# Opening on the own x block by quarters, and the last two head pairs taken half by half, in a fused attention and expert layer on eight cores

## The chip, the cores and the metric

The kernel runs on the eight cores of one Trainium2 chip. Each core takes 1024 of the 8192 rows of x, with the 512 rows ahead of them as a halo, and works alone: there is no exchange between the cores. The time is the device time of the slowest core, in microseconds (us).

## The reference, cut to what matters

```python
# attention, 32 heads of 64, window 512; x is 8192 x 2048
q, k, v = x @ Wq, x @ Wk, x @ Wv
scores = q_block @ [k_previous_block, k_block].T * 64 ** -0.5      # blocks of 512 rows
scores = scores + bias[head, distance]; masked where distance < 0 or >= 512
m = max(scores.max(-1), sink[head])
p = exp(scores - m) / (sum(exp(scores - m)) + exp(sink[head] - m))
x1 = layernorm(x + (p @ v) @ Wo)
# feed-forward: a dense matrix, and 8 experts of rank 16 of which a row takes 2
x2 = layernorm(x1 + x1 @ weight.T + sum of (x1 @ A_e.T * w_e) @ B_e.T * 2)
```

## The kernel before

**Tiles.** x lies transposed in SBUF as three blocks of 512 rows, `XT[0]` to `XT[2]`: block 0 is the halo, blocks 1 and 2 are the core's own rows. Each block comes in four quarters of 4 of the 16 slices of the inner dimension (512 KB each as bf16). Heads are taken in 16 pairs. The weights of a pair (`WK`, `WQ`, 2048 columns each, 512 KB) and of two pairs (`WV`, 1 MB) are double buffered. A projection unit is 16 matmuls of 512 columns, or 32 of 256: `k_group(pr, blk)` makes the keys of a pair for one block, `q_group(pr, n)` the queries of own half n (0 or 1), `v_group(g, tile)` the values of two tiles of 128 rows. Half 0 needs the keys and values of blocks 0 and 1, half 1 those of blocks 1 and 2.

**Stages.** The opening makes the first projections, then come 64 windows of attention, then the rest of the product with Wo, then the feed-forward. A window m takes two steps u = 2m and 2m+1; a step is 128 query rows of a pair, for both heads hh. A pair has two halves of four steps, that is four windows, and the pairs run in order 0 to 15, half 0 ahead of half 1: windows 60 to 63 are pair 15. In this text window m is counted from its first scores matmul (line 447).

**A window.** TensorE does the scores of both steps (L447), then projection units as filler; VectorE adds the bias and takes the minimum (L462), ScalarE takes the exponent (L492), VectorE normalises (L504). The probabilities are transposed by the DMA queue of SyncE (L510) or by TensorE (L516), and then copied out of PSUM by VectorE (L532) or ScalarE (L530). `by_dma(u, hh)` decides: for 8 <= u < 104 one of the four tiles of a window goes by TensorE, up to u = 119 two do, from u = 120 (pair 15) all four. One window (DMA) or half a window later `pv` multiplies with the values (L542) and ScalarE copies the result to `AT`.

**Filler.** `Feed` holds a queue of units. A window runs out the unit that is live, takes one more ahead of its transposes (`feed.begin(1 if with_pv else 3)`) and one more at its end (`feed.begin(0)`). `window_work(pr)` adds the units of a pair. The last ones are four Wo units of 15 matmuls (`EARLY`) in pair 15; the four of `LATER` and all other Wo units of the first 512 rows (16 matmuls of 512 columns each, L562) are added only when `pv(15, 0)` has been issued, in window 62. Wo on rows of half 0 needs half 0 of all 16 pairs. Sums with the residual are kept in `held_adds` until the end of a window (L588, L594).

**Halo tables.** For half 0 the bias lies in four tables `TB`, two per head, that ScalarE makes from `BI` (L338): `new_tables(pr+1, 0)` and `(pr+1, 1)` in the two windows of half 1 of the pair before, `next_tables` in the first window of half 0. For half 1 the bias is read from `BI` itself. At the start of a pair ScalarE copies the sink beside the scores (L489).

**Opening.** GpSimd issues the loads in this order: wk of pair 0, quarter 0 of x block 0, wk of pair 1, then wv in quarters between the quarters 1 to 3 of block 0, wq of pair 0, block 1, block 2, wq of pair 1, wv of the next pairs. `in_turn` interleaves four matmuls of each unit: first keys of pairs 0 and 1 and four value tiles on block 0, then queries and keys on block 1.

**Tail.** `load_wo(1)` and `(2)` are issued in the second window of pair 14, half 1 (window 59), `load_wo(3)` with window 62.

Of the kernel before, what the change touches and what calls it, by code (L numbers as in the profile page):

```python
# [16 lines left out]
NPAIR = 16  # L17
NI = 16
# [93 lines left out]
def build_program(nc):  # L112
# [125 lines left out]
    load_wk(0, 2048)  # L238
    load_x(0, (0,))
    regs = {}  # L240

    def fill_zero(g):
# [10 lines left out]
                                      allow_small_or_imprecise_dtypes=True), mark=True)  # L253
    load_wk(1, 2048)
    load_wv0(0)
    for q in range(1, 4):
        load_x(0, (q,))
        load_wv0(q)
    load_wq(0, 2048)
    load_x(1)  # L260
    load_x(2)
    load_wq(1, 2048)
    load_wv(1)
# [78 lines left out]
    def new_tables(pr, c):  # L342
        used = [ttr_tok.get((8 * pr - 6 + c, hh)) for hh in range(2)]
        halo_table(pr, c, 0, 512 - 128 * c, True, used)
        halo_table(pr, c, 512 - 128 * c, 640, False, used)

    def next_tables(pr):
        for c in (2, 3):
            used = [ttr_tok[8 * pr + c - 2, hh] for hh in range(2)]
# [72 lines left out]
    def v_single(tile):  # L422
        k, bank = next_bank()
        for i in range(NI):
            tok = put("T", lambda t, i=i: t.matmul(
                bank_ap(bank, [1, 256]), b(XT[0] + i * 512 + tile * 128, [1, 128]),
                b(WV[0] + i * 256, [1, 256]), start=(i == 0), stop=(i == NI - 1)),
                after=[wv_tok[0][i // 2], x_tok[0][i // 4], bank_free[k]], mark=(i == NI - 1))
# [5 lines left out]
    steps = [(pr, n, c) for pr in range(NPAIR) for n in range(2) for c in range(4)]  # L434
# [46 lines left out]
    slot_user = {}  # L481

    def exponent(u, hh):
# [4 lines left out]
        if n == 0 and c == 0:  # L488
# [9 lines left out]
    def normalise(u):  # L498
# [3 lines left out]
        for hh in range(2):  # L502
# [4 lines left out]
            if by_dma(u, hh):  # L507
                pr, n, c = steps[u]
                pt_tok[u, hh] = tr_tok[u, hh] = put("Y", lambda y, hh=hh, pb=pb, n=n, c=c:
                    y.dma_start_transpose(out=b(PT[n][hh] + c * 640, [128, 5], [1, 128]),  # L510
                                          in_=b(pb, [1, 640])),
                    after=[norm_tok[u, hh], pv_last.get((pr - 1, n))], dma=True)
# [9 lines left out]
    pt_tok = {}  # L522

    def unload(u, hh):
        pr, n, c = steps[u]
        dst = b(PT[n][hh] + c * 640, [1, 640])
        src = p(psT, 0, [1, 640])
        after = [tr_tok[u, hh], pv_last.get((pr - 1, n))]
        if pr == 15 and c % 2:
# [5 lines left out]
    def pv(pr, n):  # L535
        g = pr // 2
        u = pr * 8 + n * 4
        ready = [pt_tok[u + c, hh] for c in range(4) for hh in range(2)]
        for kb in (3, 4, 2, 5, 1, 6, 0, 7):
            c0, c1 = max(0, kb - 4), min(3, kb)  # L540
            for hh in range(2):
# [468 lines left out]
```

How the kernel before makes its waits and increments, by code:

```python
            def run(eng):  # L70
                for fn, waits, signal in items:
                    for s, v in waits:
                        eng.wait_ge(sems[s], v)
                    ins = fn(eng)
                    if signal is not None:
                        ins.then_inc(sems[signal[0]], signal[1])
# [870 lines left out]
    def finish_all(y):  # L947
        ins = None
        for s in DMA_RING["Y"]:
            if plan.value[s]:
                ins = y.wait_ge(sems[s], plan.value[s])
        return ins
```

## Time and profile before

| | us |
|---|---|
| median of 3 runs | 874.34 |
| the three runs | 873.76, 874.34, 876.27 |
| profiled execution, span of its slowest core (core 2) | 876.8 |
| spans of its other seven cores | 868.7 to 871.9 |
| TensorE busy on core 2 | 814.2 |
| first window starts (core 2) | 58.74 |
| window 60 (pair 15) starts | 591.05 |
| last `pv` starts | 646.60 |

The profile is one execution. It lists for each engine the instructions in order with start and length in us, and in brackets the idle time ahead of them with what ended it. A matmul's length reaches into the next one's start, so distances are taken from start to start.

### The profile page before, as it was taken

The page shows a single profiled execution, that of the slowest core. Times are in us where ns is not written, and L with a number is a line of the kernel's source. Part 1 is how long each engine was busy: PE and PEld are TensorE (multiplying, and loading weights), DVE is VectorE, ACT ScalarE, POOL GpSimd, SP SyncE. Part 2 cuts the span into 40 slices and gives each one's busy share as a digit, 9 for nine tenths or more (in the row PEclk, how much of TensorE's full clock was granted, in tenths as well). Part 3 has the DMA queues.
Part 4 walks back from the last instruction along what each step waited for, and adds up shares of the span by engine and source line. Part 5 has one row for each costly group of instructions (what it writes and reads, how often), then busy time and mean ns, then how long its engine had stood idle before and what let it go on. Part 6 is the DMA issues. An engine that isn't in the chain of part 4 may idle for free.

```text
span 876.8 us, 17337 instructions; the slowest of 8 cores (868.7 to 876.8 us)
## 1 busy us (share of the span) xinstructions
PE 814.2 (93%) x5556; PEld 462.1 (53%) x5637; DVE 492.1 (56%) x1276; ACT 453.1 (52%) x993; POOL 123.9 (14%) x233
## 2 busy tenths in 40 slices
PE   3599999979999999999999999998799999998995
PEld 1345565656656647656556566563344445454443
DVE  2026666646666666666666666656565436546443
ACT  2145676746767667676777676765400512134101
POOL 7001302302122031030130114002000000000000
PEclk9889999999999999999999999999799999999998
DMA  9999999797697697797898869739939465003212
GB/s 125 161 168 146 90 137 140 84 141 112 86 173 115 88 158 93 129 151 97 129 114 130 139 130 175 118 74 166 191 84 220 106 121 97 1 1 145 96 49 96
DMA packets 150857, 104.72 MB, mean 119 GB/s; under 512 B 115024, under 2 KB 138576, under 8 KB 149232
## 3 DMA queue, kind: packets, MB, share of 16 engines
q0 software_dynamic: 32544, 53.52, 41.0%
q1 hardware_dynamic: 118224, 50.08, 33.0%
q8 instruction: 47, 0.77, 0.4%
q14 instruction: 42, 0.34, 0.2%
HBM read 117.53 MB, written 8.49 MB: 144 GB/s over the span
## 4 chain that ended last, share of the span: by engine, by line
PE 80%; DMA 6%; DVE 4%; issue 4%; ACT 3%; POOL 1%; SPq 1%; DVEq 0%; ACTq 0%; POOLq 0%
PE psS L379 11%; PE psS L681 10%; PE psS L410 9%; PE psP L410 8%; PE psS L562 8%; PE psP L392 8%; PE psP L379 6%; PE psS L447 5%; PE psT L542 4%; DMA sb<-xt 4%; PE psT L516 4%; PE psS L392 3%; PE psP L562 2%; DMA sb<-sb 2%; ACT sb L492 1%
## 5 line engine op out<-in xcount | busy, mean ns | idle before, releaser
L462 DVE CUSTOM_DVE_ANT_0 sb<-psS,sb 128x640 f32<-128x640 f32 x256 | 218.7, 882 | 170.5 <-PE psS L447 141.4
L492 ACT ACTIVATE sb<-sb 128x641 bf16<-128x641 f32 x256 | 212.3, 830 | 114.9 <-DVE sb L462 107.5
L379 PE MATMUL psS<-sb 128*128 128x512 bf16 x480 | 115.6, 383 | 3.0 <-DMA sb<-wk 1.5
L681 PE MATMUL psS<-sb 128*128 128x512 bf16 (+1 forms) x437 | 98.3, 375 | 0.6
L504 DVE TENSOR_SCALAR sb<-sb 128x640 bf16<-128x640 bf16 x256 | 88.8, 388 | 14.1 <-DVE sb L500 0.5
L410 PE MATMUL psP<-sb 128*128 128x256 bf16 x736 | 86.9, 273 | 0.1
L562 PE MATMUL psS<-sb 128*128 128x512 bf16 x376 | 86.4, 379 | 0.5
L410 PE MATMUL psS<-sb 128*128 128x256 bf16 x736 | 85.4, 273 | 0.0
L392 PE MATMUL psP<-sb 128*128 128x512 bf16 x347 | 81.1, 379 | 2.1 <-issue 1.4
L338 ACT ACTIVATE sb<-sb 128x512 f32<-128x512 f32 (+2 forms) x192 | 76.2, 470 | 6.4 <-DMA sb<-gscr 6.4
L379 PE MATMUL psP<-sb 128*128 128x512 bf16 x257 | 64.7, 387 | 15.2 <-DMA sb<-xt 14.7
L588 DVE TENSOR_TENSOR sb<-psS,sb 128x512 f32<-128x512 f32 (+1 forms) x56 | 38.2, 683 | 70.3 <-PE psS L689 32.8
L410 PEld LDWEIGHTS psS<-sb 128*128 128x128 bf16 x736 | 71.6, 98 | 11.5
L410 PEld LDWEIGHTS psP<-sb 128*128 128x128 bf16 x736 | 69.7, 98 | 14.2 <-issue 6.5
L379 PEld LDWEIGHTS psS<-sb 128*128 128x128 bf16 x496 | 47.7, 99 | 52.7 <-issue 4.7
L532 DVE COPY sb<-psT 128x640 bf16<-128x640 bf16 x84 | 41.1, 489 | 52.4 <-PE psT L516 52.4
L681 PEld LDWEIGHTS psS<-sb 128*128 128x128 bf16 x448 | 43.2, 98 | 48.2
L198 POOL DMA_DIRECT2D sb<-wk x58 | 31.3, 570 | 223.4 <-PE psS L379 166.7
L562 PEld LDWEIGHTS psS<-sb 128*128 128x128 bf16 x386 | 37.0, 98 | 41.6
L392 PEld LDWEIGHTS psP<-sb 128*128 128x128 bf16 x368 | 34.0, 98 | 43.6 <-issue 6.1
L602 ACT ACTIVATE sb<-sb 128x1 f32<-128x1 f32 x16 | 4.7, 292 | 101.1 <-DVE sb L600 101.1
L516 PE MATMUL psT<-sb 128*128 128x128 bf16 x460 | 41.0, 220 | 11.5 <-DVE sb L504 8.8
(111 smaller groups left out, 816.8 us busy)
## 6 DMA issues: line engine op xcount, KB each, us to landing
sb<-gscr SPq DMA_DIRECT2D x32, 320.0 KB, 9.4
sb<-wt POOLq DMA_DIRECT2D x4, 2048.0 KB, 14.8
sb<-wv POOLq DMA_DIRECT2D x56, 128.0 KB, 7.8
sb<-wk POOLq DMA_DIRECT2D x56, 128.0 KB, 9.9
sb<-wq POOLq DMA_DIRECT2D x56, 128.0 KB, 10.1
y<-sb SPq DMA_DIRECT2D x14, 512.0 KB, 3.3
sb<-xt POOLq DMA_DIRECT2D x12, 512.0 KB, 39.7
sb<-wo POOLq DMA_DIRECT2D x12, 512.0 KB, 23.1
```

What stands on the lines that cost most here:

```text
L338: tok = put("S", lambda e, dst=dst, src=src, fn=fn, bias=bias: e.activation(dst, src, fn, bias=bias), after=after + [bias_tok[pr, hh], t_f ...
L379: tok = put("T", lambda t, i=i: t.matmul(bank_ap(bank, [1, 512]), b(WK[pr % 2] + i * 128, [1, 128]), b(XT[blk] + i * 512, [1, 512]), start ...
L392: tok = put("T", lambda t, i=i: t.matmul(bank_ap(bank, [1, 512]), b(WQ[pr % 2] + i * 128, [1, 128]), b(XT[blk + 1] + i * 512, [1, 512]), s ...
L410: tok = put("T", lambda t, i=i, half=half, blk=blk, part=part: t.matmul(p(tens, off + 256 * half, [1, 256]), b(XT[blk] + i * 512 + part * ...
L447: tok = put("T", lambda t, hh=hh, base=base, c0=c0, w=w, tile=tile: t.matmul(p(psS[hh], base + c0, [1, w]), b(QT[pr % 2] + tile * 128, [1, ...
L462: tok = put("V", lambda v: v.tensor_tensor_reduce(out=f(SX[hh], [1, 640]), in0=p(psS[hh], T1 if c % 2 else T0, [1, 640]), in1=f(table, [1, ...
L492: e_tok[u, hh] = put("S", lambda s: s.activation(b(pslot(u, hh), [1, 641]), f(SX[hh], [1, 641]), ACT.Exp, bias=f(st + 4 * hh + 2, [1, 1]), ...
L504: norm_tok[u, hh] = put("V", lambda v, hh=hh, pb=pb: v.tensor_scalar_mul(b(pb, [1, 640]), b(pb, [1, 640]), f(st + 12 + 2 * hh, [1, 1])), a ...
L516: tr_tok[u, hh] = put("T", lambda t, k=k: t.transpose(p(psT, k * 128, [1, 128]), b(pslot(u, hh) + k * 128, [1, 128]), b(IDB, [1, 128])), a ...
L532: tok = put("V", lambda v: v.tensor_copy(dst, src), after=after, mark=True)
L562: return put("T", lambda e: e.matmul(bank_ap(bank, [1, 512]), b(AT + i * 1024 + t * 128, [1, 128]), b(WO[oc] + i * 512, [1, 512]), start=f ...
L681: put("T", lambda e, i=i: e.matmul(bank_ap(bank, [1, w]), b(AT + i * 1024 + t * 128, [1, 128]), b(WT[oc] + i * 512 + c0, [1, w]), start=(i ...
```

## The change

The opening loads quarter by quarter what belongs together: a quarter of x block 1 and the quarters of wk, wq and wv of pair 0 that go with it; then block 2; then wk and wq of pair 1; the halo block 0 last but for the next wv. Its first interleaved group is keys and queries of pair 0 and value tiles 4 to 7 on block 1, its second keys and queries on block 2 and tiles 8 to 11. So pair 0 takes half 1 first, then half 0. The projections on the halo and those of pair 1 become filler of windows 0 to 3.

The list `halves` sets the order of halves: (0,1), (0,0), then pairs 1 to 13 as before, then (14,0), (15,0), (14,1), (15,1). `place` finds the step of a half; `later` says which half of a pair comes last. The buffers `PT` alternate by half in this order. Transposes by DMA end at u = 115 in place of 119. Both tables of a pair are made in one window ahead of (1,0) and of (15,0). The sink is copied at the start of each half.

`dense_work` lists all filler at once: 120 projection units, then two Wo units of 15 matmuls (`BEGUN`), then the others of the first 512 rows. The loads of Wo and of the residual move with it (`tail_loads`): `load_wo(1)` to (14,0), `load_wo(2)` to (15,0), `load_wo(3)` to (14,1).

```diff
-    load_wk(0, 2048)
-    load_x(0, (0,))
+    def load_opening(q):
+        load_x(1, (q,))
+        for dst, src, tok in ((WK[0], wk_in, wk_tok), (WQ[0], wq_in, wq_tok)):
+            tok.setdefault(0, []).append(load_cast(
+                dst + 512 * q, src, 0, NI * 128, 512, c0=512 * q))
+        load_wv0(q)
+
+    load_opening(0)
...
+    for q in range(1, 4):
+        load_opening(q)
+    load_x(2)
     load_wk(1, 2048)
...
     load_wq(1, 2048)
+    load_x(0)
     load_wv(1)
...
-    steps = [(pr, n, c) for pr in range(NPAIR) for n in range(2) for c in range(4)]
+    halves = [(0, 1), (0, 0)] + [(pr, n) for pr in range(1, NPAIR - 2) for n in range(2)] + [
+        (NPAIR - 2, 0), (NPAIR - 1, 0), (NPAIR - 2, 1), (NPAIR - 1, 1)]
+    steps = [(pr, n, c) for pr, n in halves for c in range(4)]
+    place = {step: u for u, step in enumerate(steps)}
+    later = {pr: n for pr, n in halves}
...
-        return 4 <= u < 120
+        return 4 <= u < 116
...
-        if n == 0 and c == 0:
+        if c == 0:
...
-    feed.add(lambda k: in_turn(k_group(0, 0), k_group(1, 0), *(v_single(t) for t in range(4))))
+    feed.add(lambda k: in_turn(k_group(0, 1), q_group(0, 0), *(v_single(t) for t in range(4, 8))))
+    feed.add(lambda k: in_turn(k_group(0, 2), q_group(0, 1), *(v_single(t) for t in range(8, 12))))
     feed.drain()
-    for c in range(2):
-        new_tables(0, c)
-    feed.add(lambda k: in_turn(q_group(0, 0, 5), k_group(0, 1, 6), k_group(1, 1, 0)))
-    feed.drain()
...
+        k_unit(1, 1)
+        k_unit(1, 2)
+        q_unit(1, 0)
+        k_unit(0, 0)
+        v_units(0, (0, 2))
+        k_unit(1, 0)
+        q_unit(1, 1)
...
+        for t, oc in BEGUN:
+            wo_unit(t, oc, 0, NI - 1)
+        for oc in range(4):
+            for t in range(4):
+                if (t, oc) not in BEGUN:
+                    wo_unit(t, oc)
...
+        if (pr, n, c) == (14, 0, 2):
+            load_wo(1, [wk_done[15], wv_done[7]])
+        if (pr, n, c) == (15, 0, 0):
+            load_wo(2, [wq_done[15], wk_done[15], wv_done[7]])
+        if (pr, n, c) == (15, 0, 2):
+            load_r(1, "G", [wk_done[14], wq_done[14]])
...
-            load_bias(1, x_tok[2][3])
+            load_bias(1, x_tok[0][3])
...
+        elif following in ((1, 0, 0), (15, 0, 0)):
+            for k in range(2):
+                new_tables(pr + 1, k)
```

**The opening on TensorE.** Ahead of the first scores, the end of the first interleaved group and most of the second; L379 is keys, L392 queries, L425 value tiles (after: L382, L395, L428). Before:

```order
L379 MATMUL psP<-sb 128x512 x4
L379 MATMUL psS<-sb 128x512 x4
L425 MATMUL psS<-sb 128x256 x16
L392 MATMUL psS<-sb 128x512 x4
L379 MATMUL psS<-sb 128x512 x4
L379 MATMUL psP<-sb 128x512 x4
```

Now:

```order
L382 MATMUL psP<-sb 128x512 x4
L395 MATMUL psS<-sb 128x512 x4
L428 MATMUL psS<-sb 128x256 x16
L382 MATMUL psS<-sb 128x512 x4
L395 MATMUL psP<-sb 128x512 x4
L428 MATMUL psS<-sb 128x256 x16
```

A quarter of the second group is the work of 16 matmuls of 512 columns in place of 12, so the opening holds 16 more of these.

**The tail on TensorE.** Window 62, from its filler to its `pv`, and what stands behind it; L562 is Wo, L516 the transposes, L542 `pv`, L447 the scores (after: L572, L525, L552, L455). Before:

```order
L562 MATMUL psP<-sb 128x512 x15
L516 MATMUL psT<-sb 128x128 x20
L542 MATMUL psT<-sb 64x512 x4
L542 MATMUL psT<-sb 64x384 x4
L542 MATMUL psT<-sb 64x256 x4
L542 MATMUL psT<-sb 64x128 x4
```

Now:

```order
L572 MATMUL psP<-sb 128x512 x13
L572 MATMUL psS<-sb 128x512 x4
L525 MATMUL psT<-sb 128x128 x5
L572 MATMUL psS<-sb 128x512 x4
L525 MATMUL psT<-sb 128x128 x5
L572 MATMUL psS<-sb 128x512 x4
L525 MATMUL psT<-sb 128x128 x5
L572 MATMUL psS<-sb 128x512 x4
L525 MATMUL psT<-sb 128x128 x5
L552 MATMUL psT<-sb 64x512 x4
```

A whole Wo unit stands between the transposes, where none stood.

**The tables on ScalarE.** Window 57, after its four exponents; L338 makes tables, L418 and L385 copy projections out of PSUM, L399 queries, L551 the result of `pv` (after: L341, L421, L388, L402, L561). Before:

```order
L492 ACTIVATE sb<-sb 128x641 x4
L385 ACTIVATE sb<-psP 128x512
L385 ACTIVATE sb<-psS 128x512
L551 ACTIVATE sb<-psT 128x512
```

Now:

```order
L501 ACTIVATE sb<-sb 128x641 x4
L402 ACTIVATE sb<-psP 128x4x128
L341 ACTIVATE sb<-sb 128x512 x2
L341 ACTIVATE sb<-sb 128x128 x2
L341 ACTIVATE sb<-sb 128x384 x2
L341 ACTIVATE sb<-sb 128x256 x2
L402 ACTIVATE sb<-psS 128x4x128
L561 ACTIVATE sb<-psT 128x512
```

Eight table operations now stand ahead of the copy that frees the PSUM bank of the next scores.

## Rows read from the trace of the kernel before

**Rows 1.** The page: span, busy time (share) and instructions; granted clock in 40 slices.

```profile
span 876.8 us, 17337 instructions; the slowest of 8 cores (868.7 to 876.8 us)
...
PE 814.2 (93%) x5556; PEld 462.1 (53%) x5637; DVE 492.1 (56%) x1276; ACT 453.1 (52%) x993; POOL 123.9 (14%) x233
...
PEclk9889999999999999999999999999799999999998
```

**Rows 2.** Timeline of TensorE in the opening: start, length, line, shapes, [idle before <-releaser].

```profile
34.27 3.53 PE L425 MATMUL psS<-sb 128*128 128x256 bf16 x16 [2.11 <-DMA sb<-wv]
45.32 1.44 PE L392 MATMUL psS<-sb 128*128 128x512 bf16 x3 [7.53 <-DMA sb<-xt]
46.98 1.91 PE L379 MATMUL psS<-sb 128*128 128x512 bf16 x4 [0.22 <-issue]
...
57.74 1.03 PE L379 MATMUL psP<-sb 128*128 128x512 bf16 x4
58.74 0.72 PE L447 MATMUL psS<-sb 64*128 64x384 bf16 x8
```

**Rows 3.** Three single loads of GpSimd: issue time ("8.3 to 8.3"), then time to landing.

```profile
L198 POOL DMA_DIRECT2D sb<-wq x1: 599/599/599, 8.3 to 8.3; - x1
...
DMA to landing us min/median/max: 31.1/31.1/31.1
```

```profile
L198 POOL DMA_DIRECT2D sb<-xt x1: 627/627/627, 9.8 to 9.8; - x1
...
DMA to landing us min/median/max: 41.0/41.0/41.0
```

```profile
L198 POOL DMA_DIRECT2D sb<-xt x1: 671/671/671, 12.4 to 12.4; - x1
...
DMA to landing us min/median/max: 54.1/54.1/54.1
```

**Rows 4.** Timeline of TensorE, windows 57 to 63 and what follows; L447 opens a window.

```profile
563.25 0.72 PE L447 MATMUL psS<-sb 64*128 64x384 bf16 x8
...
572.73 0.72 PE L447 MATMUL psS<-sb 64*128 64x384 bf16 x8
...
591.05 0.72 PE L447 MATMUL psS<-sb 64*128 64x384 bf16 x8
...
602.07 0.72 PE L447 MATMUL psS<-sb 64*128 64x384 bf16 x8
...
611.79 0.44 PE L516 MATMUL psT<-sb 128*128 128x128 bf16 x5 [0.30 <-ACT sb L530]
613.17 1.28 PE L542 MATMUL psT<-sb 128*64 128x512 bf16 x16 [0.94 <-ACT sb L530]
614.38 0.72 PE L447 MATMUL psS<-sb 64*128 64x384 bf16 x8
...
628.26 1.25 PE L447 MATMUL psS<-sb 64*128 64x384 bf16 x8
...
646.60 1.28 PE L542 MATMUL psT<-sb 128*64 128x512 bf16 x16
...
655.38 20.88 PE L562 MATMUL psS<-sb 128*128 128x512 bf16 x94
```

**Rows 5.** Timeline of ScalarE: a copy in window 57, tables in window 58.

```profile
568.79 0.57 ACT L385 ACTIVATE sb<-psP 128x512 bf16<-128x512 f32 x1
...
578.75 1.72 ACT L338 ACTIVATE sb<-sb 128x512 f32<-128x512 f32 x4
```

**Rows 6.** Costliest groups by line and shape: busy us, mean ns, idle before and its releasers.

```profile
L462 DVE CUSTOM_DVE_ANT_0 sb<-psS,sb 128x640 f32<-128x640 f32 x256 | 218.7, 882 | 170.5 <-PE psS L447 141.4 <-ACT sb L492 22.6 <-ACT sb L489 6.6
```

**Rows 7.** The page, part 6: queue, count, KB each, median us from issue to landing.

```profile
sb<-wk POOLq DMA_DIRECT2D x56, 128.0 KB, 9.9
```

**Rows 8.** Transposes by DMA issued from 170 to 190 us: who waited, time to landing.

```profile
  PE psT L542: 4.3, 1
...
DMA to landing us min/median/max: 4.0/9.5/17.7
```

More of the change, by code:

```diff
@@ L342, in new_tables @@
     def new_tables(pr, c):
-        used = [ttr_tok.get((8 * pr - 6 + c, hh)) for hh in range(2)]
+        used = [ttr_tok.get((place.get((pr - 1, 0, c + 2)), hh)) for hh in range(2)]
         halo_table(pr, c, 0, 512 - 128 * c, True, used)
@@ L348, in next_tables @@
         for c in (2, 3):
-            used = [ttr_tok[8 * pr + c - 2, hh] for hh in range(2)]
+            used = [ttr_tok[place[pr, 0, c - 2], hh] for hh in range(2)]
             halo_table(pr, c, 512 - 128 * c, 768 - 128 * c, False, used)
@@ L425, in v_single @@
             tok = put("T", lambda t, i=i: t.matmul(
-                bank_ap(bank, [1, 256]), b(XT[0] + i * 512 + tile * 128, [1, 128]),
+                bank_ap(bank, [1, 256]), b(XT[tile // 4] + i * 512 + tile % 4 * 128, [1, 128]),
                 b(WV[0] + i * 256, [1, 256]), start=(i == 0), stop=(i == NI - 1)),
-                after=[wv_tok[0][i // 2], x_tok[0][i // 4], bank_free[k]], mark=(i == NI - 1))
+                after=[wv_tok[0][i // 2], x_tok[tile // 4][i // 4], bank_free[k]],
+                mark=(i == NI - 1))
             yield 256
@@ L524, in unload @@
     def unload(u, hh):
-        pr, n, c = steps[u]
-        dst = b(PT[n][hh] + c * 640, [1, 640])
+        c, half = u % 4, u // 4
+        dst = b(PT[half % 2][hh] + c * 640, [1, 640])
         src = p(psT, 0, [1, 640])
-        after = [tr_tok[u, hh], pv_last.get((pr - 1, n))]
-        if pr == 15 and c % 2:
+        after = [tr_tok[u, hh], pv_half.get(half - 2)]
+        if u >= 116 and c % 2:
             tok = put("S", lambda s: s.activation(dst, src, ACT.Copy), after=after, mark=True)
@@ L536, in pv @@
         g = pr // 2
-        u = pr * 8 + n * 4
+        u = place[pr, n, 0]
+        pt = PT[u // 4 % 2]
         ready = [pt_tok[u + c, hh] for c in range(4) for hh in range(2)]
@@ L798, in pv_due, with tail_loads @@
             pv(pr, n)
[L799 to L807 removed]
+    def tail_loads(pr, n, c):
+        if (pr, n, c) == (14, 0, 2):
[4 more added lines that the diff above has]
+            load_r(1, "G", [wk_done[14], wq_done[14]])
+        if (pr, n, c) == (14, 1, 0):
+            load_r(2, "G", [wv_done[7]])
+            load_r(3, "G", [wk_done[15], wq_done[15]])
+            load_wo(3, [wk_done[15], wq_done[15], wv_done[7]])
     U = len(steps) - 2
[L810 removed]
+    dense_work()
     feed.begin(0)
@@ L847, in build_program @@
             next_tables(pr)
-        if n == 1 and pr + 1 < NPAIR:
+        following = steps[u + 2] if u < U else None
+        if pr == 0 and n == 1:
+            new_tables(0, c // 2)
+        elif n == 1 and pr + 1 < NPAIR - 1:
             new_tables(pr + 1, c // 2)
+        elif following in ((1, 0, 0), (15, 0, 0)):
+            for k in range(2):
+                new_tables(pr + 1, k)
         turns = [(w, hh) for w in (u, u + 1) for hh in range(2) if not by_dma(w, hh)]
```

96 lines of the change are left out of this document (36 added, 60 removed).

## The prediction

> **What bounds the kernel now.** I read the page first: TensorE is busy 814.2 of 876.8 us, and its granted clock falls in slices 1 and 2 and in slice 28 (614 to 636 us) [rows 1]. No other engine is above 56%. A gain can thus only come from time in which TensorE stands or runs slowly, and the clock names two places. The timeline shows both. In the opening TensorE waits 2.11 us for a load at 34.27 and 7.53 us at 45.32, and the first window begins at 58.74 [rows 2]. In the tail window 62 takes 628.26 - 614.38 = 13.88 us with one unit of filler (and a low clock at its end), against 11.02 and 12.31 for windows 60 and 61 with two units [rows 4]. Between the two the windows are full. The number of matmuls is the same before and after, so what counts is when they are done. I measure the change from start of window 0 to the last `pv`, and by the Wo matmuls left behind it.
>
> One full-clock matmul of 512 columns costs 20.88 / 96 = 0.217 us (94 of the 96 that stand there are recorded) [rows 4]; a unit of 16 is 3.47 us.
>
> **The opening.** Loads land in the order of their issue, so I place the new ones by cumulated bytes. Before, 4.0 MB are in when the last wv quarter lands and L425 goes on at 34.27 [rows 2], 4.5 MB at 8.3 + 31.1 = 39.4 (wq), 5.0 MB at 45.3 (first quarter of block 1, [rows 2]), 6.0 MB at 9.8 + 41.0 = 50.8, 8.5 MB at 12.4 + 54.1 = 66.5 [rows 3]. After, the first interleaved group needs the same 4.0 MB (x block 1, wk, wq, wv of pair 0) and has the same work, so it ends as before, near 37.8 (45.32 less 7.53 idle). The four quarters of block 2 are next: 39.4, 45.3, about 48, 50.8. Each brings 3.47 us of work. The first is done at half clock: four matmuls took 1.91 us at 46.98 against 1.03 at 57.74 [rows 2], so it takes up to 6.9 us and ends near 46.3. Three at full clock give 56.7. The scores then wait for the copies of the last value tiles, 0.3 us. So **window 0 starts at 57.0** where it started at 58.74, with 16 more matmuls done. Bounds: if the clock is full from 45.3 on and nothing else intervenes, 45.3 + 3 x 3.47 = 55.7; if the second quarter is slow too, 60.
>
> wk and wq of pair 0 now come as eight pieces of 128 KB and not as two of 512 KB. I count nothing for it, since sixteen busy DMA engines have other pieces queued behind; the bound on the other side is the windows' own weights, which come as eight such pieces together and take 9.9 us in the median to land [rows 7], where 1 MB in the opening takes 6.2 (below): 3.7 us. A rule of the Trainium skill speaks against this part: DMA: Bandwidth & Descriptors, section Bandwidth, wants 1 MB and more per DMA, and measured 138 GB/s with 64 KB and 341 with 1 MB. By the first figure the 1.05 MB take an estimated 7.6 us, by the second 3.1, so that the change would give 4.5 us back and end at 873.5. No row here shows single pieces on an idle queue.
>
> **Windows 0 to 3.** Their filler changes by name and not by size. wk and wq of pair 1 are needed at 58 and 67, and lie at 6.5 and 7.0 MB, in at 54 and 57 by the 3.1 us per 0.5 MB between 6.0 and 8.5 MB [rows 3]. The halo is in at 66.5 + 3.1 = 69.6; its first user, a unit of window 1, reaches its last quarter after 72. The bias load of pair 1, held on SyncE's queue by that token, leaves 3 us later, with window 3 as its user. No cost. The queue of GpSimd gets six more issues, all ahead of need.
>
> **Sinks.** The copy at the start of each half 1 is new. VectorE waited 6.6 us for 32 of them [rows 6], 0.4 us per half. In windows with one transpose on TensorE VectorE has slack and it costs nothing; in those with two or four I take 0.3 us, near the upper end of 0 to 0.4, since transposes wait for VectorE there: (13,1) once, and in the tail below.
>
> **Tables.** ScalarE's eight table operations stand together in window 57, twice 1.72 us [rows 5]. They start after the copy at 568.79 + 0.48, end at 572.7, and the copy behind them (0.6) ends at 573.3, where the next scores began at 572.73 [rows 4, 5]. These scores need that bank: 0.6 us. In window 3 another bank is used, so little.
>
> **The tail.** From the start of window 57 to the last `pv`: before 646.60 - 563.25 = 83.35 us [rows 4]. After, windows 58 to 63 all have four transposes on TensorE, where before 60 to 63 had. Such a window is set by a chain, not by its filler: transposes wait for VectorE, and share one PSUM bank. Prices: 11.02 without `pv` (window 60, with sink), 12.31 with (window 61, no sink), the difference between having and lacking a sink 0.3. Windows 57 to 62 are then 9.48 + 0.6, 11.02, 12.31, 12.6, 10.73, 12.6. Window 63: its last transposes start 611.79 - 602.07 = 9.72 in [rows 4], end 0.3 later, then 48 matmuls of filler at 0.217 give 10.4: 20.45. The sum is 89.8 us, **6.5 longer**. But more is done: before, 125 Wo matmuls stand ahead of the last `pv`, after 174 (2 x 15 and 9 x 16). The 49 are **10.6 us** less behind it, where TensorE is dense in both. What hides there: the late loads are issued at `pv` and lose 10.6 us of cover, but their first user comes 82 matmuls plus a unit (21 us) after, and six free PSUM banks stand behind that.
>
> **Sum.** (57.0 - 58.74) + 0.3 + 6.5 - 10.6 = -5.5; with about 0.2 for window 3, **-5.3 us**. Of this the opening is 1.7 + 3.5 = 5.2 and the tail hardly anything: filling window 62's hole (6 us) is paid back by two more windows with four transposes and by the `pv` behind them. Against the profiled span this is 876.8 - 5.3 = 871.5. That execution has on core 2 one late transpose that others lack [rows 8]; the runs' median is 874.34, so 869.0.
>
> **Rivals.** *Slow clock over two quarters.* If window 0 starts at 60 the sum is -2.3: 872.0. For it: the clock had been low from before 45.32 to past 46.98 [rows 2]. Against it: the wait ahead is 1.6 us in place of 7.5.
>
> *Both ends better.* If the restart is at full clock (55.7) and the Wo filler under the transposes shortens the chain, by 0.3 us in each of six windows: -8.4, 866.0. Against it: the waits are on VectorE and ScalarE.
>
> *Slower: late transposes.* The loads of Wo (8 x 512 KB) now start in window 56 or 57, when the last transposes by DMA of (14,0) are issued, and `pv` of (14,0) in window 59 waits for these. It has 25 us. Transposes landed within 17.7 us at worst, and that one cost a wait of 4.3 us and a slow restart [rows 8]. If they queued behind all 4 MB and the residual of tile 1 behind them reached VectorE late too, a stall of 9 us follows: 878. It decides from 25 us of landing. The skill's page on DMA (Queues, rings and completion order) says each DMA engine takes turns between rings by packet, so that a transpose is not behind the whole of another ring; the 17.7 us do not contradict it.
>
> *Small pieces.* If the eight pieces cost the 3.7 us of the bound above, block 2 comes that much later, window 0 starts at 60.7, and the sum is -1.6: 872.7. This is also where the skill's rule on small DMAs points. For it: the stretch to 50.8 us is paced by loads. Against it: the 9.9 us were measured beside transposes and bias loads.
>
> **How the numbers follow.** Forecast (867 to 871) 0.56, slow clock 0.15, small pieces 0.12, better 0.10, slower 0.07. What a measurement of this kernel can tell from no change is 0.3%, 2.6 us: under 871.7 is faster. About half of the slow-clock case and a quarter of the small-pieces case lie there: faster 0.56 + 0.10 + 0.07 + 0.03 = 0.76, same 0.17, slower 0.07. The range 865.5 to 873.0 leaves out the slower case and the far ends of small pieces and better.
>
> **What would show it.** First scores at 56 to 58; the second group's value matmuls at half clock only until about 46. Windows 58 to 63 as in the list; no clock drop in slice 28; 82 Wo matmuls of the first rows behind the last `pv`, which starts near 652 on a core with a late transpose as core 2 has it (563.25 - 1.7 + 0.3 + 89.8), and 6 us sooner on one without. Wrong if `pv` of window 59 waits for a DMA, if an add (L588 before) waits for a residual, or if windows with four transposes cost other than 11 to 12.6.

## The result, and the profile after

The change makes the kernel slower: 886.12 us (median of 4 runs, 884.65 to 886.82) against 874.05 for the kernel before (4 runs, 873.57 to 876.27). The ratio is 1.0125, with a 95% interval of 1.0103 to 1.0146. The prediction had 869.0 and a range up to 873.0, so it is wrong by 17 us and by its sign. Some executions run with the cores of one or both dies at a lowered clock and take longer; all medians, ranges and ratios here leave these out.

From the page of the profiled execution, the lines that answer to [rows 1]:

```profile
span 885.3 us, 17554 instructions; the slowest of 8 cores (877.5 to 885.3 us)
...
PE 824.4 (93%) x5657; PEld 463.0 (52%) x5657; DVE 491.9 (56%) x1274; ACT 458.9 (52%) x1031; POOL 124.8 (14%) x239
...
PEclk9689999999999999999999999997999999999998
```

The granted clock still dips in two places, counting slices from 0: in the opening (slices 1 and 2) and in slice 27 (597 to 620 us), where it was slice 28 before. TensorE's busy time rose by 10 us with the same work. How much of that is matmuls at half clock this page doesn't tell, since it has 5657 of them recorded against 5556 before. Both dips have a wait ahead of them.

**The opening.** Timeline of TensorE on core 1, the slowest, where [rows 2] stood before (start, length, line, shapes, [idle before <-releaser]):

```profile
36.30 1.87 PE L382 MATMUL psP<-sb 128*128 128x512 bf16 x4 [2.65 <-DMA sb<-wk]
39.88 1.86 PE L395 MATMUL psS<-sb 128*128 128x512 bf16 x4 [1.72 <-DMA sb<-wq]
42.83 3.57 PE L428 MATMUL psS<-sb 128*128 128x256 bf16 x16 [1.08 <-DMA sb<-wv]
46.20 1.21 PE L382 MATMUL psS<-sb 128*128 128x512 bf16 x4
...
52.05 1.02 PE L382 MATMUL psS<-sb 128*128 128x512 bf16 x4 [2.03 <-DMA sb<-xt]
...
64.23 0.33 PE L455 MATMUL psS<-sb 64*128 64x384 bf16 x1
```

The last wv quarter releases its matmuls at 42.83; before, the load that completed the same 4 MB released them at 34.27 [rows 2]. The last two quarters of the first group no longer wait for x but for the 128 KB pieces of wk and wq. Everything behind them is late too: the second group starts at 46.20 and still has to wait for its second quarter at 52.05, and the first scores come at 64.23. On the eight cores they come at 60.9 to 64.2, 62.0 in the mean; before it was 57.6 to 59.7, 58.6 in the mean; the forecast was 57.0.

**The tail.** Timeline of TensorE on the same core, where [rows 4] stood: the starts of windows 57, 58 and 59, the last transposes of window 59, its `pv`, window 60 and the last `pv`.

```profile
565.17 0.72 PE L455 MATMUL psS<-sb 64*128 64x384 bf16 x8
...
575.16 0.72 PE L455 MATMUL psS<-sb 64*128 64x384 bf16 x8 [0.45 <-ACT sb L402]
...
586.29 0.72 PE L455 MATMUL psS<-sb 64*128 64x384 bf16 x8
...
596.00 0.44 PE L525 MATMUL psT<-sb 128*128 128x128 bf16 x5
606.67 2.35 PE L552 MATMUL psT<-sb 128*64 128x512 bf16 x16 [10.23 <-DMA sb<-sb]
608.95 1.10 PE L455 MATMUL psS<-sb 64*128 64x384 bf16 x8
...
665.33 1.28 PE L552 MATMUL psT<-sb 128*64 128x512 bf16 x16
```

The `pv` of window 59 waits 10.23 us for a DMA, runs at half clock (2.35 us against 1.28), and window 59 takes 22.66 us where 12.31 were expected. All eight cores have this wait: it is 10.1 us on core 3, 4.7 and 5.3 on cores 0 and 5. The DMA is a transpose. The two that `pv` needs, on core 1, each with its issue time and its time to landing:

```profile
L519 SPq DMA_TRANSPOSE sb<-sb x1: 1434/1434/1434, 570.8 to 570.8; - x1
...
DMA to landing us min/median/max: 21.1/21.1/21.1
```

```profile
L519 SPq DMA_TRANSPOSE sb<-sb x1: 4416/4416/4416, 572.5 to 572.5; - x1
...
who waited for it (us, times):
  PE psT L552: 10.2, 1
...
DMA to landing us min/median/max: 33.9/33.9/33.9
```

And what GpSimd's queue issued at that time, from its timeline:

```profile
564.91 0.53 POOL L198 DMA_DIRECT2D sb<-wo  x1 [30.68 <-PE psT L525]
565.69 1.58 POOL L198 DMA_DIRECT2D sb<-wo  x3 [0.25 <-issue]
569.40 2.12 POOL L198 DMA_DIRECT2D sb<-wo  x4 [2.13 <-PE psP L395]
574.13 0.53 POOL L753 DMA_DIRECT2D sb<-xr  x1 [2.60 <-PE psS L395]
```

Of the eight loads of Wo (4 MB, issued from 564.9 to 571.0) all but the last left ahead of the first transpose, and all ahead of the second, which was issued at 572.5. The second one landed at 606.4, after all of Wo (by 595.7), after the residual issued at 574.13 (24.4 us to landing, 598.5) and after the one issued at 585.93 (18.5 us, 604.4). The clock in the stall, from the busy time by stretches (the stretch and its length in us, then the busy time of PE, PEld, DVE, ACT and POOL, then the granted clock, the busy share of the DMA engines, and the GB/s that they moved):

```profile
595.00:600.00 5.00, 1.36 (x10) 0.49 (x7) 0.00 (x0) 1.90 (x3) 2.66 (x5) 0.95 1.04 373
600.00:605.00 5.00, 0.00 (x0) 0.00 (x0) 0.00 (x0) 0.00 (x0) 0.00 (x0) 0.50 0.98 199
```

TensorE stands from 596.4, and its clock is at the lower of its two levels (0.50 of full) from about 600.

So there are two losses, one at each end, and the windows themselves are as forecast: windows 57 and 58 on this core take 9.99 and 11.13 us, where the list of the prediction has 10.08 and 11.02.

### The profile page after: what moved, and what is told of

Same layout as the page of the kernel before. It is cut to its first block, busy times and chain, and to the rows that moved or that the text cites. A ratio compares the mean times of both kernels' runs of the same rounds, so it can differ in the third digit from the quotient of the medians.

```text
span 885.3 us, 17554 instructions; the slowest of 8 cores (877.5 to 885.3 us)
## 1 busy us (share of the span) xinstructions
PE 824.4 (93%) x5657; PEld 463.0 (52%) x5657; DVE 491.9 (56%) x1274; ACT 458.9 (52%) x1031; POOL 124.8 (14%) x239
## 2 busy tenths in 40 slices
DMA packets 149034, 104.07 MB, mean 118 GB/s; under 512 B 112432, under 2 KB 137008, under 8 KB 147408
## 4 chain that ended last, share of the span: by engine, by line
PE 78%; DMA 8%; DVE 4%; ACT 4%; issue 3%; POOL 1%; DVEq 0%; ACTq 0%; SPq 0%; POOLq 0%
PE psP L382 10%; PE psS L691 9%; PE psS L413 8%; PE psS L572 8%; PE psP L413 7%; PE psS L395 7%; PE psS L382 6%; PE psS L455 5%; DMA sb<-xt 5%; PE psT L552 4%; DMA sb<-sb 4%; PE psP L395 4%; PE psT L525 3%; PE psP L572 2%; ACT sb L501 2%
## 5 line engine op out<-in xcount | busy, mean ns | idle before, releaser
L382 PE MATMUL psP<-sb 128*128 128x512 bf16 x480 | 114.2, 384 | 14.9 <-DMA sb<-wk 14.9
L513 DVE TENSOR_SCALAR sb<-sb 128x640 bf16<-128x640 bf16 x256 | 89.5, 391 | 14.1 <-DVE sb L509 0.5
L395 PE MATMUL psS<-sb 128*128 128x512 bf16 x352 | 86.2, 386 | 5.3 <-DMA sb<-wq 5.3
L572 PE MATMUL psS<-sb 128*128 128x512 bf16 x385 | 87.5, 379 | 0.0
L413 PE MATMUL psS<-sb 128*128 128x256 bf16 x704 | 82.7, 273 | 0.0
L413 PE MATMUL psP<-sb 128*128 128x256 bf16 x704 | 81.0, 273 | 0.0
L382 PEld LDWEIGHTS psP<-sb 128*128 128x128 bf16 x480 | 43.7, 98 | 68.1 <-issue 24.4
L341 ACT ACTIVATE sb<-sb 128x512 f32<-128x512 f32 (+2 forms) x192 | 76.0, 470 | 0.0
L413 PEld LDWEIGHTS psP<-sb 128*128 128x128 bf16 x704 | 67.0, 98 | 13.3 <-issue 5.8
L413 PEld LDWEIGHTS psS<-sb 128*128 128x128 bf16 x704 | 68.1, 98 | 9.5 <-issue 0.2
L382 PE MATMUL psS<-sb 128*128 128x512 bf16 x288 | 67.4, 380 | 2.2 <-DMA sb<-xt 2.0
L691 PEld LDWEIGHTS psS<-sb 128*128 128x128 bf16 x448 | 43.2, 98 | 46.7
L572 PEld LDWEIGHTS psS<-sb 128*128 128x128 bf16 x385 | 36.8, 98 | 40.8
L395 PEld LDWEIGHTS psS<-sb 128*128 128x128 bf16 x352 | 33.6, 99 | 43.3 <-issue 9.0
L552 PE MATMUL psT<-sb 128*64 128x256 bf16 (+3 forms) x512 | 41.9, 307 | 12.2 <-DMA sb<-sb 10.2
L525 PE MATMUL psT<-sb 128*128 128x128 bf16 x480 | 42.3, 218 | 11.2 <-DVE sb L513 10.0
```

What stands on the lines that cost most here:

```text
L341: tok = put("S", lambda e, dst=dst, src=src, fn=fn, bias=bias: e.activation(dst, src, fn, bias=bias), after=after + [bias_tok[pr, hh], t_f ...
L382: tok = put("T", lambda t, i=i: t.matmul(bank_ap(bank, [1, 512]), b(WK[pr % 2] + i * 128, [1, 128]), b(XT[blk] + i * 512, [1, 512]), start ...
L395: tok = put("T", lambda t, i=i: t.matmul(bank_ap(bank, [1, 512]), b(WQ[pr % 2] + i * 128, [1, 128]), b(XT[blk + 1] + i * 512, [1, 512]), s ...
L413: tok = put("T", lambda t, i=i, half=half, blk=blk, part=part: t.matmul(p(tens, off + 256 * half, [1, 256]), b(XT[blk] + i * 512 + part * ...
L513: norm_tok[u, hh] = put("V", lambda v, hh=hh, pb=pb: v.tensor_scalar_mul(b(pb, [1, 640]), b(pb, [1, 640]), f(st + 12 + 2 * hh, [1, 1])), a ...
L525: tr_tok[u, hh] = put("T", lambda t, k=k: t.transpose(p(psT, k * 128, [1, 128]), b(pslot(u, hh) + k * 128, [1, 128]), b(IDB, [1, 128])), a ...
```

## The experiments

Theory: each end has its own fault. In the opening it is the placing of small loads between large ones, in the tail it is Wo's loads that are issued ahead of the last transposes by DMA. Rivals: the number of pieces (wherever they stand), the new order of work in the opening as such, TensorE's transposes in windows 58 and 59, and the volume of Wo rather than its packets. The kernel before, run beside these, took 872.9 us beside the whole loads, its own loads cut up, Wo held back and both mended, and 874.8 beside the other four. The changed kernel's 886.1 comes from a third set of runs, in which the kernel before took 874.05. So a difference to 886.1 carries a doubt of about 1 us; against the kernel before that ran beside it, the changed kernel is 12.1 us longer.

### Whole loads of wk and wq in the opening

```diff
-        for dst, src, tok in ((WK[0], wk_in, wk_tok), (WQ[0], wq_in, wq_tok)):
-            tok.setdefault(0, []).append(load_cast(
-                dst + 512 * q, src, 0, NI * 128, 512, c0=512 * q))
+        if q == 0:
+            load_wk(0, 2048)
+            load_wq(0, 2048)
```

> The changed kernel with wk and wq of pair 0 loaded as one DMA of 512 KB each, both right behind the first quarter of x block 1, in place of eight of 128 KB; nothing else differs. Small pieces: the 8 us by which the changed kernel's first 4 MB landed late go away, the first scores start near 57 and not 61 to 64, and the time falls by 5 to 7 us, to 879 to 881. Rival, the order of the blocks or the wait for the bias table holds the loads back, not their size: the first scores stay beyond 61 and the time stays at 886 within 1.5. The tail stays as it is: window 59 waits 5 to 10 us for a DMA under both.

Measured: 879.7 us, ratio 1.0082 (1.0062 to 1.0102), 6.4 us less than the changed kernel (6.8 us over the kernel before, in place of 12.1). First scores at 54.5 to 56.4 us, 55.5 in the mean: 6.5 us sooner than in the changed kernel and 3.1 sooner than in the kernel before. TensorE on core 1, the first quarter of the second group and the scores:

```profile
39.76 1.02 PE L382 MATMUL psS<-sb 128*128 128x512 bf16 x4 [0.84 <-DMA sb<-xt]
...
56.04 0.33 PE L455 MATMUL psS<-sb 64*128 64x384 bf16 x1
```

The second group begins 6.4 us sooner than at 46.20, and when it was forecast (39.76 against 39.4), so the idea of the opening is sound. The stall of the tail stays (window 59 is 17.0 to 22.9 us).

### The same pieces in the kernel before

```diff
-    load_wk(0, 2048)
+    load_wk(0, 512)
...
-    load_wq(0, 2048)
+    load_wq(0, 512)
```

> The kernel before with wk and wq of pair 0 as four DMAs of 128 KB each, at the places where the whole ones were issued; nothing else differs. Small pieces cost by their number: 8 pieces cost 8 us in the changed kernel, the 4 of wk and 4 of wq here should land the first quarter of block 1 some 6 to 8 us later, the second group starts at 51 to 53 and not 45, and the time is 880 to 882. Rival, size alone costs nothing: 874 within 1.5, and then the cost in the changed kernel comes from the pieces standing singly between large ones.

Measured: 873.9 us, ratio 1.0007 (0.9988 to 1.0026). First scores at 56.7 to 59.3, 57.7 in the mean, no later than without the edit (58.6). On core 4 the four pieces of wk landed at 4.8, 6.8, 9.6 and 10.7 us and those of wq at 39.8, 40.4, 41.1 and 41.7. The second four, with other loads ahead of them on the queue, land 0.6 us apart. So eight small loads as such, in two rows of four, cost nothing here.

### The pieces in a row in the changed kernel

```diff
-        for dst, src, tok in ((WK[0], wk_in, wk_tok), (WQ[0], wq_in, wq_tok)):
-            tok.setdefault(0, []).append(load_cast(
-                dst + 512 * q, src, 0, NI * 128, 512, c0=512 * q))
+        if q == 0:
+            load_wk(0, 512)
+            load_wq(0, 512)
```

> The changed kernel, but the eight loads of 128 KB of wk and wq of pair 0 are issued one right behind the other, after the first quarter of x block 1, and not two at a time between loads of 512 KB. In the changed kernel (886) the first scores started at 61.3 to 64.2 us; with two whole loads of 512 KB (879.7) at 56.0. Theory: a small piece is dear only when it stands between large ones on the queue, because it is short of data for the sixteen DMA engines while the large one beside it fills them; eight pieces in a row land 0.6 us apart, as in the kernel before with its two loads cut up. Then first scores at 56 to 57.5 and a time of 880 (879 to 881.5). Rival: each piece costs about a microsecond wherever it stands in this opening: first scores above 61 and 884 to 886.

Measured: 885.0 us (882.6 to 888.6), ratio 1.0121 (1.0084 to 1.0158). By its time the theory fell, but the trace shows two things in it. Four of the cores start their scores at 55.2 to 55.7, as with whole loads; the other four at 58.3 to 60.7. The mean is 57.5, so that 4.5 of the 6.5 us are won by the place alone. TensorE on core 4, one of the late ones:

```profile
43.76 1.86 PE L382 MATMUL psS<-sb 128*128 128x512 bf16 x4 [2.84 <-DMA sb<-xt]
...
50.13 1.03 PE L382 MATMUL psS<-sb 128*128 128x512 bf16 x4
...
60.65 0.33 PE L455 MATMUL psS<-sb 64*128 64x384 bf16 x1
```

The first quarter of block 2 landed at 43.6 us here, and at 42.5 to 43.9 on the other late cores; on the early ones it was in at 39.6 to 41.0, as with whole loads (39.6), and in the changed kernel at 45.8 (core 1). Behind that quarter TensorE has no wait, only the 13.9 us of its four quarters, of which on core 4 the first runs at half clock: the forecast's rival of the slow clock, here worth 3 us. So the place of the pieces holds most of the loss; that four cores still get their data 3 us late, and four do not, isn't explained. The stretch from 16 to 28 us shows what the place does, here on core 2 of the kernel before, core 1 of the changed one, core 1 with whole loads and core 4 with the pieces in a row (columns as above):

```profile
16.00:28.00 12.00, 10.46 (x54) 6.02 (x56) 2.00 (x4) 2.60 (x3) 1.96 (x4) 1.00 1.06 175
16.00:28.00 12.00, 6.84 (x34) 3.29 (x31) 2.02 (x4) 2.54 (x3) 5.03 (x10) 0.86 1.06 132
16.00:28.00 12.00, 10.60 (x52) 5.61 (x52) 2.00 (x4) 3.30 (x4) 1.87 (x4) 1.00 1.05 170
16.00:28.00 12.00, 8.34 (x43) 4.47 (x41) 2.40 (x10) 3.63 (x4) 5.45 (x10) 1.00 1.05 161
```

With the pieces scattered the DMA engines are nearly as busy as in the others (0.96 to 1.06 on the eight cores, 1.05 to 1.07 before), but they move less: 107 to 134 GB/s on the eight cores, where it is 161 to 175 before, 166 to 178 with whole loads and 159 to 174 in a row. So taken together they don't stand idle for want of data, as the theory had it; why they move less in the same busy time is open. The rest of the time is the tail: the stall was longer on the late cores (window 59 took 29.2 us on core 3, 22.9 to 23.4 on the other late ones, 14.1 to 17.5 on the early ones). A kernel with this stall cannot show 5 us of the opening in its time; the first scores can.

### Wo behind the last transposes

```diff
-        if (pr, n, c) == (14, 0, 2):
-            load_wo(1, [wk_done[15], wv_done[7]])
         if (pr, n, c) == (15, 0, 0):
-            load_wo(2, [wq_done[15], wk_done[15], wv_done[7]])
+            load_wo(1, [wk_done[15], wv_done[7], pt_tok[114, 1], pt_tok[115, 1]])
         if (pr, n, c) == (15, 0, 2):
             load_r(1, "G", [wk_done[14], wq_done[14]])
+            load_wo(2, [wq_done[15], wk_done[15], wv_done[7]])
```

> The changed kernel with the loads of Wo blocks 1 and 2 held until the last two transposes by DMA (steps 114 and 115) have landed: block 1 issued in window 58 behind a wait on them, block 2 behind the residual of tile 1. Theory, the transposes are starved by the Wo loads in flight: they land within 10 us in place of 21 and 34, the multiplication with the values in window 59 doesn't wait, window 59 takes 12.3 us in place of 17 to 23, and the time falls by 9 to 11 us, to 875 to 877. Rival, the transposes are late by themselves or by the residual loads: the wait stays over 4 us and the time over 882.

Measured: 876.0 us, ratio 1.0038 (1.0016 to 1.0061), 10.1 us less than the changed kernel (3.1 us over the kernel before, in place of 12.1). TensorE on core 3, windows 58, 59, the `pv` of window 59, and window 60:

```profile
571.22 0.72 PE L455 MATMUL psS<-sb 64*128 64x384 bf16 x8 [0.45 <-ACT sb L402]
582.39 0.72 PE L455 MATMUL psS<-sb 64*128 64x384 bf16 x8
593.49 1.28 PE L552 MATMUL psT<-sb 128*64 128x512 bf16 x16 [0.95 <-ACT sb L539]
594.70 0.72 PE L455 MATMUL psS<-sb 64*128 64x384 bf16 x8
```

The stall is gone: windows 58 and 59 take 11.2 and 12.3 us on every core. The first scores are as late as in the changed kernel (59.6 to 62.8).

### Both ends mended

The two edits together (whole loads, and Wo behind the transposes).

> Both of the other two edits together: whole loads of wk and wq of pair 0, and Wo blocks 1 and 2 behind the last transposes by DMA. If these two are all that separated the forecast from the result, the time is the forecast's, 869 (867 to 872), 0.5 to 0.8% under the kernel before, with first scores near 57 and windows 58 to 63 of 11 to 12.6 us. Rival, a third cost hides behind them (the halo block last, the tables in one window, the later cover of the late loads): 873 or more.

Measured: 869.9 us (869.1 to 870.0), ratio 0.9965 (0.9953 to 0.9977). This version beats both kernels, by 3.0 us the one before and by 16 us the changed one. GpSimd's timeline and the two last transposes on core 0:

```profile
566.28 2.12 POOL L198 DMA_DIRECT2D sb<-wo  x4 [41.04 <-DMA sb<-sb]
```

```profile
L519 SPq DMA_TRANSPOSE sb<-sb x2: 1199/1200/1201, 561.4 to 563.1; - x2
...
DMA to landing us min/median/max: 2.6/2.6/2.6
```

A transpose that took 33.9 us beside Wo takes 2.6 without it, and the loads of Wo, which leave 0.6 us after it has landed, still come in time. From 886.1 the two edits give 6.4 and 10.1 us apart and 16.2 together; against the kernel before that ran beside each it is 5.2 and 9.0 apart and 15.1 together. Either way the two faults add up to within 1 us, and they are most of the 17 us that the forecast missed. They are not all: the forecast was 5.3 us less than the kernel before, and the mended kernel is 3.0 less than the one that ran beside it (0.35%, where 0.5 to 0.8% was expected).

### Wo in small pieces

```diff
-            load_wo(1, [wk_done[15], wv_done[7]])
+            load_wo(1, [wk_done[15], wv_done[7]], width=512)
...
-            load_wo(2, [wq_done[15], wk_done[15], wv_done[7]])
+            load_wo(2, [wq_done[15], wk_done[15], wv_done[7]], width=512)
```

> The changed kernel, but Wo of the second and third 512 columns comes in 32 pieces of 128 KB and not in 8 of 512 KB, at the same places in the program. The bytes are the same; a row of a piece is 1 KB in SBUF (2 KB in DRAM) and not 4 KB (8 KB). Theory of the turns: the DMA engines take a packet from each queue in turn, so a transpose of some 700 packets under 512 B waits in each turn for one packet of Wo, and the wait grows with that packet; with packets of a quarter of the size the last two transposes before pv of window 59 land after at most half of the 21 to 34 us, the stall of 4.7 to 10.8 us falls below 3, window 59 takes 12 to 15 us and the time is 876 to 880. Rival, volume: the transposes wait for the 4 MB whatever their packets are: landing over 20 us, window 59 above 17 us, 885 to 887. A third thing that can happen: GpSimd takes longer to issue 32 loads than 8, which alone would delay the residual of tile 1.

Measured: 875.6 us, ratio 1.0009 (0.9998 to 1.0019). Core 6, the timeline of GpSimd, the last transpose, and TensorE at the `pv` of window 59:

```profile
564.92 16.52 POOL L198 DMA_DIRECT2D sb<-wo  x31 [0.24 <-issue]
```

```profile
L519 SPq DMA_TRANSPOSE sb<-sb x1: 1572/1572/1572, 571.8 to 571.8; - x1
...
DMA to landing us min/median/max: 13.3/13.3/13.3
```

```profile
596.61 1.28 PE L552 MATMUL psT<-sb 128*64 128x512 bf16 x16 [0.95 <-ACT sb L539]
```

The same bytes from the same place no longer stall anything: window 59 is 12.3 us on all cores. That agrees with the theory of turns by packet. The view of the changed kernel's DMAs counts 160 transposes, and of packets:

```profile
DMA packets 149034, 104.07 MB, mean 118 GB/s; under 512 B 112432, under 2 KB 137008, under 8 KB 147408
```

If the 112,432 short packets are mostly theirs, that is some 700 a transpose, 44 for each of 16 engines. No run shows that a packet of this count is what an engine takes in a turn; if it is, and each of the 44 lets one row of a 512 KB piece by (4 KB; at the 170 to 190 GB/s of those stretches 0.36 us on one engine), a transpose takes an estimated 16 us beside such loads, and the second of two 32: measured 21.1 and 33.9. With rows of 1 KB it would be a quarter of that, and 13.3 is more. But the edit has a second effect: 32 issues take 17 us (564.1 to 581.2) where 8 took 6.6 (564.9 to 571.5), so that at 571.8 only about 13 of the 32 pieces stood on the queue. The run shows that volume alone isn't the cause; it doesn't part packet size from the depth of the queue.

### The last transposes by TensorE

```diff
-        return 4 <= u < 116
+        return 4 <= u < 112
```

> The changed kernel, but the transposes by DMA end four steps earlier (at step 111 in place of 115), so that TensorE transposes all tiles of windows 56 and 57 and pv of window 59 waits for no DMA. The loads of Wo stay where they are. If the late transposes are the whole of the tail's loss, the stall of 4.7 to 10.8 us goes and the two windows get 1.5 to 2 us longer each (four transposes in place of two: 11 to 12.3 against 9.1 to 10): 877 to 880. Rival: the loads of Wo also slow other things in these windows (weights of pair 15, adds that wait for the residual); then another stall of some us appears behind window 59 and the time stays at 883 to 886.

Measured: 878.8 us, ratio 1.0047 (1.0032 to 1.0063), 7.3 us less than the changed kernel. TensorE on core 0, the `pv` in window 58, and window 59:

```profile
588.98 1.28 PE L552 MATMUL psT<-sb 128*64 128x512 bf16 x16 [0.73 <-ACT sb L539]
590.19 0.72 PE L455 MATMUL psS<-sb 64*128 64x384 bf16 x8
```

No `pv` waits for a DMA (the kernel is 4.1 us over the one before, in place of 12.1). Windows 56 to 59 take 10.82, 11.80, 12.95 and 10.69, which is 46.3 us on each core, where they took 52.9 on core 1 of the changed kernel (9.14, 9.99, 11.13, 22.66) and 42.6 with Wo held back. Nothing else stalls in these windows, so Wo's loads harmed only the transposes there. This cure moves four tiles from the DMA to TensorE (156 transposes by DMA are left of 160) and costs 3.7 us against holding the loads back.

### The opening alone

The mended opening, and from pair 1 on the order of halves, the rule for transposes, the Wo units and the places of the loads of the kernel before.

```diff
-    halves = [(0, 1), (0, 0)] + [(pr, n) for pr in range(1, NPAIR - 2) for n in range(2)] + [
-        (NPAIR - 2, 0), (NPAIR - 1, 0), (NPAIR - 2, 1), (NPAIR - 1, 1)]
+    halves = [(0, 1), (0, 0)] + [(pr, n) for pr in range(1, NPAIR) for n in range(2)]
...
-        return 4 <= u < 116
+        return 4 <= u < 120
...
+        if (pr, n, c) == (14, 1, 2):
+            load_r(2, "G", [wv_done[7]])
+            load_wo(1, [wk_done[15], wv_done[7]])
+            load_wo(2, [wq_done[15], wv_done[7]])
```

> The opening of the changed kernel with wk and wq of pair 0 as two whole loads, halves (0,1), (0,0), and from pair 1 on the order, transposes, loads of Wo and Wo units of the kernel before. It tests the split of the forecast, which gave the opening 5.2 us and the tail 0.1 to 0.3. With both ends mended the kernel takes 869.9 against 874. If the split is right: 869 to 870.5, the same as with both ends, since the longer stretch up to the last pv (89.5 against 83.4 us) and the 49 Wo matmuls less behind it cancel. Rival: the opening's filler only refills windows that had slack later, and the 4 us come from the tail: 872.5 to 874. First scores at 56 to 57 in both cases.

Measured: 888.2 us, ratio 1.0155 (1.0139 to 1.0171). Neither expectation held, since the stall of the changed kernel came up in a kernel that has none of its tail. On core 7, GpSimd, the last transpose, and the `pv` of window 61 with the scores behind it:

```profile
582.29 2.12 POOL L198 DMA_DIRECT2D sb<-wo  x4 [3.94 <-PE psP L382]
```

```profile
L518 SPq DMA_TRANSPOSE sb<-sb x1: 5003/5003/5003, 586.0 to 586.0; - x1
...
DMA to landing us min/median/max: 34.6/34.6/34.6
```

```profile
620.88 2.35 PE L551 MATMUL psT<-sb 128*64 128x512 bf16 x16 [12.35 <-DMA sb<-sb]
623.16 1.02 PE L454 MATMUL psS<-sb 64*128 64x384 bf16 x8
```

In the kernel before, these loads stand at the same place in the program, and GpSimd's timeline on core 2 has them here:

```profile
590.52 1.59 POOL L198 DMA_DIRECT2D sb<-wo  x3 [4.06 <-PE psS L379]
```

They are held by the last matmul of the keys of pair 15, and the last transpose had been issued at 589.2. The margin was 1.3 us (1.3 to 1.7 on the eight cores), and the program states it nowhere: it came from a token that guards a buffer. With the mended opening one unit of projections has been done early, that token comes half a window sooner, and the loads pass the transpose: on core 7 they leave 5.2 us ahead of the start of window 60 (582.29 and 587.48), in the kernel before 0.5 us ahead of it (585.53 and 586.06). So the same stall was met in two kernels; in the changed one it was cured by one wait, here no run tried that.

The run says something on the split too, as an estimate. Windows 61 and 62 took 39.9 us on core 7 and 26.1 before (12.31 + 13.76, core 3). Without the 13.8 us it would stand at 874.4, level with the kernel before (874.8). By this estimate the opening alone gives nothing: its scores start 1.9 us sooner in the mean, windows 0 to 55 take that back, and the 16 matmuls done early find no use, since the Wo units of the kernel before cannot start sooner; 125 of them stand ahead of the last `pv`, as before. A version with the wait that cures the stall was not run, so this stays an estimate.

## Why the prediction was wrong, point by point

The steps of the sum can be read off core by core. Core 0 of the kernel before is an undisturbed one; core 1 is the slowest of the changed kernel; core 0 of the mended one can be set beside that of the kernel before.

| us | before, core 0 | changed, core 1 | both mended, core 0 | forecast against before |
|---|---|---|---|---|
| start of window 0 | 58.04 | 64.23 | 54.82 | -1.7 |
| windows 0 to 55 | 489.54 | 491.80 | 491.82 | +0.5 |
| window 56 to the last `pv` | 91.90 | 109.30 | 98.65 | +6.5 |
| from there to the end | 230.2 | 219.97 | 220.01 | -10.6 |
| span | 869.7 | 885.3 | 865.3 | -5.3 |

**Wrong: "I count nothing for it" (the eight pieces).** The reason given, that busy DMA engines have other pieces queued behind, holds for the two rows of four pieces in the kernel before. It doesn't hold for pieces that stand two by two between loads of 512 and 256 KB: the engines were nearly as busy and moved 107 to 134 GB/s in place of 166 to 178. With all eight in a row in the changed opening 2.0 of the 6.5 us were left. The price was 6.5 us at the first scores, and the bound on the other side, 3.7 us from [rows 7], was too low as well: it came from eight pieces that follow one another, which is not the case that the change makes. The term is that of the rival "small pieces", which had 0.12 and 872.7; even as a rival it was mis-sized by 3 us.

**Wrong: the place of Wo's loads.** The stall was named as the rival "late transposes", with its place and its point of decision (25 us of landing), and it got 0.07. The landing was 21.1 and 33.9 us. The step that failed is "Transposes landed within 17.7 us at worst", taken as what they would do here: 17.7 is the longest landing of all 164 transposes on core 2 of the kernel before, but none of these had the 4 MB of Wo queued ahead. And the rule of the Trainium skill (DMA: Bandwidth & Descriptors, Queues, rings and completion order), that an engine takes turns between rings by packet, was taken to protect a transpose from what is queued on another ring. The 33.9 us show that here it doesn't: a transpose of some 700 short packets, an estimate from the profile's count, would let as many packets of the other ring by. The trace doesn't contradict the rule so read: the last transpose landed after every load that had been issued ahead of it and after two of 1 MB issued behind it. That it is packet size and not the number of queued loads that decides is not shown. The price came out near the one named, 9 us: the stall is 4.7 to 10.8 us.

**Right for the most part, once these two are out.** With both ends mended the time is 869.9 where 869.0 was forecast; as a gain over the kernel before that is 3.0 us in the medians and 4.4 on core 0, where 5.3 was forecast. The windows of the tail on core 3 are 10.00, 11.17, 12.32, 12.55, 10.52, 12.60 for windows 57 to 62, against 10.08, 11.02, 12.31, 12.6, 10.73, 12.6; from window 57 to the last `pv` it is 89.5 us against 89.8. The last column's +6.5 came out as 98.65 - 91.90 = 6.8. The 49 Wo matmuls gave 230.2 - 220.0 = 10.2 against 10.6. One reading of the prediction is off without harm: it takes the copy at 568.79 for 0.48 us, where [rows 5] has 0.57, so its 0.6 us for the tables should have been 0.7; window 57 became 0.5 us longer.

**Two sizes that were off and, by luck, cancelled.** The opening was better than forecast: 58.04 - 54.82 = 3.2 us, against 1.7. TensorE on core 0 of the mended kernel, the first and second quarter of the second group:

```profile
39.15 0.98 PE L382 MATMUL psS<-sb 128*128 128x512 bf16 x3 [4.43 <-DMA sb<-xt]
...
44.30 1.03 PE L382 MATMUL psS<-sb 128*128 128x512 bf16 x4
```

The first quarter comes as forecast (39.15 against 39.4) and takes 5.2 us where 6.9 were forecast for half clock and 3.5 is full clock: it is slow for a part only. On six of the other cores it takes 5.2 to 6.0 us, on core 1 3.5. On core 0 no wait follows it. But windows 0 to 55 took 2.3 us more, against 0.5: pair 0 0.7, the first window of pair 1 0.3, pair 13 0.7, and about 0.05 in each pair between. The sink's copy was priced from VectorE's slack; on core 1 of the changed kernel the scores of window 0 already wait for it (0.36 us), and the total wait of VectorE's line for it went from 6.6 us [rows 6] to 13.4. What share of the 2.3 us it holds was not measured.

```profile
L470 DVE CUSTOM_DVE_ANT_0 sb<-psS,sb 128x640 f32<-128x640 f32 x256 | 219.1, 883 | 186.9 <-PE psS L455 151.8 <-ACT sb L501 21.7 <-ACT sb L498 13.4
```

**Wrong in its reason: the split.** "Of this the opening is 1.7 + 3.5 = 5.2 and the tail hardly anything" treated the ends as a sum. The 3.5 us of matmuls done early are worth something only if Wo units are there to fill the windows at the end, and those are there only with the tail's new order of halves. That is argued from the program; by the estimate above the opening alone is worth about nothing, but no run without the stall shows it. If it is so, neither end holds the gain by itself.

**Right: what would show it wrong.** "Wrong if `pv` of window 59 waits for a DMA" is the row at 606.67.

## What to carry to other kernels

When a change moves loads, go through every DMA that is in flight or issued within some 10 us behind them, the short-packet ones first: a transpose by DMA took 33.9 us beside 512 KB loads and 2.6 us with these held back by one wait. If an order on two queues is wanted, write it as a wait; here it had been kept by 1.3 to 1.7 us of chance, and an unrelated speedup broke it. And take a bound from a row that has the same neighbours, not only the same size: eight pieces of 128 KB in two rows of four cost nothing, the same eight scattered two by two among larger loads 6.5 us at the first scores.

## What the runs showed of the hardware that was not expected

- The transpose by DMA landed in 2.6 us with the loads of Wo held back, in 13.3 beside loads whose rows are 1 KB in SBUF, and in 20 to 35 beside loads whose rows are 4 KB (the last two ahead of `pv` on the eight cores). Whether it is the size of the packets or how many are queued is open.
- Pieces of 128 KB that stand two by two between loads of 512 and 256 KB set the loads behind them back. The last load of the first 4 MB released TensorE at 40.5 to 42.8 us, before at 34.3 to 37.0, which is 6.1 us later in the mean of the eight cores, while from 16 to 28 us the DMA engines were nearly as busy (a share of 0.96 to 1.06 against 1.05 to 1.07) and moved over a quarter less (107 to 134 GB/s against 161 to 175). What in them makes this wasn't measured.
- The wait right ahead of some work does not tell at which clock it runs. With the pieces in a row, core 7 waited 2.95 us for block 2 and went on at full clock (1.02 us for four matmuls); core 2 waited 1.91 us, with 1.99 us shortly before, and went on at half (1.86).
